# A graph-attention layer's edge loop: node biases added in part by VectorE, masked gathers left out, one tile in sixteen supers fetched row by row from SyncE

**Profile.** One profiled execution on the slowest core, in us unless ns is written; L12 is line 12 of the kernel. 1 busy time (PEld: TensorE's weight loads), 2 busy tenths in 40 slices (PEclk: granted clock), 3 DMA queues, 4 the chain that ended last, 5 costly groups with the idle time before them and its releaser, 6 DMA issues.

```text
span 2106.1 us, 37800 instructions
## 1 busy us (share of the span) xinstructions
PE 1599.5 (76%) x10024; PEld 1289.2 (61%) x10024; DVE 1006.6 (48%) x2244; ACT 438.4 (21%) x1194; POOL 1573.3 (75%) x1675
## 2 busy tenths in 40 slices
PE   6997777877777777777777777778777777777775
PEld 3666666666666666566666566566666565666664
DVE  5454544444444444454455455445444444544443
ACT  3442111112112111112112121111111121111111
POOL 7767777777777777777777777777777777777775
PEclk9999877677777778777787777777777777777776
DMA  7523333333333333333333333333333333333332
GB/s 176 136 74 86 95 94 89 94 89 94 94 88 93 94 89 94 92 89 93 93 90 94 93 93 89 93 94 93 88 93 88 94 93 91 90 93 94 87 87 64
DMA packets 240690, 197.28 MB, mean 94 GB/s; under 512 B 146758, under 2 KB 212506, under 8 KB 240462
## 3 DMA queue, kind: packets, MB, share of 16 engines
q0 software_dynamic: 53248, 106.54, 19.9%
q1 hardware_dynamic: 186675, 89.62, 16.2%
q10 hardware_dynamic: 664, 0.13, 0.1%
HBM read 179.67 MB, written 16.42 MB: 93 GB/s over the span
## 4 chain that ended last, share of the span: by engine, by line
SPq 45%; DMA 18%; issue 17%; POOL 8%; PE 8%; DVE 3%; ACTq 0%; ACT 0%; POOLq 0%; DVEq 0%
DMA out<-out_win 18%; SPq L315 16%; SPq L308 9%; SPq L312 9%; POOL acc L407 7%; SPq L324 6%; SPq L298 4%; PE bank_pair L884 4%; DVE out_win L789 2%; PE bank_pair L881 2%; POOL kv L407 1%; PE wide L868 1%; SPq L323 0%; PE bank_pair L938 0%; DMA attr<-in_edge_attr 0%
## 5 line engine op out<-in xcount | busy, mean ns | idle before, releaser
L407 POOL DMA_INDIRECT acc<-kv_table,idx_slot x1200 | 1132.7, 944 | 375.8 <-issue 361.2
L407 POOL DMA_INDIRECT kv<-kv_table,idx_slot x384 | 362.3, 943 | 117.7 <-issue 114.9
L789 DVE TENSOR_TENSOR out_win<-wide,x_win 128x64 f32<-128x64 f32 x208 | 46.7, 225 | 838.7 <-DMA out<-out_win 788.2
L930 PE MATMUL wide<-ident,attr 128*128 128x128 f32 x832 | 188.6, 367 | 235.5 <-DMA attr<-in_edge_attr 233.2
L938 PE MATMUL bank_pair<-w_edge,attrT 128*128 128x128 f32 x1664 | 361.7, 385 | 0.0
L938 PEld LDWEIGHTS bank_pair<-w_edge,attrT 128*128 128x128 f32 x1664 | 310.2, 279 | 73.8 <-issue 73.8
L988 PE MATMUL wide<-msg,onehot 128*64 128x64 f32 x1664 | 157.6, 245 | 224.4 <-DVE msg L769 223.7
L973 PE MATMUL bank_pair<-q_win,onehotT 128*128 128x128 f32 x1664 | 299.0, 340 | 0.2 <-issue 0.2
L988 PEld LDWEIGHTS wide<-msg,onehot 128*64 128x64 f32 x1664 | 127.8, 153 | 265.4 <-issue 234.7
L973 PEld LDWEIGHTS bank_pair<-q_win,onehotT 128*128 128x128 f32 x1664 | 286.8, 259 | 0.4 <-issue 0.4
L930 PEld LDWEIGHTS wide<-ident,attr 128*128 128x128 f32 x832 | 120.0, 181 | 264.6 <-DMA attr<-in_edge_attr 213.1
(11 more groups left out here) (100 smaller groups left out, 1350.8 us busy)
## 6 DMA issues: line engine op xcount, KB each, us to landing
attr<-in_edge_attr SPq DMA_DIRECT2D x208, 256.0 KB
acc<-kv_table,idx_slot POOLq DMA_INDIRECT x1200
q_win<-q_table SPq DMA_DIRECT2D x416, 16.0 KB
x_win<-in_x SPq DMA_DIRECT2D x416, 16.0 KB
out<-out_win SPq DMA_DIRECT2D x416, 16.0 KB
kv<-kv_table,idx_slot POOLq DMA_INDIRECT x384
kv_table<-kvq_out SPq DMA_DIRECT2D x10, 560.0 KB
q_table<-kvq_out SPq DMA_DIRECT2D x10, 280.0 KB
```

Of the source, the lines that this page charges most:

```text
L407: pool.indirect_dma_start(kv[k][:, t, :], None, kv_table, bass.IndirectOffsetOnAxis(idx_slot[k][:, t:t + 1], 0)).then_inc(kv_gathered[k], 16)
L930: last = nc.tensor.transpose(attrT_ps[:, g, :], attr[s].rearrange("p h g f -> p (h g f)")[:, 2 * g * F:2 * (g + 1) * F], ident[:])
```

**Old kernel.**

| | |
|---|---|
| median of 3 runs | 2107.68 us (2107.28 to 2108.73) |
| profiled execution, time and span | 2107.94 us, 2106.1 us |
| GpSimd busy | 1573.3 us (75%), 1,675 instructions |
| TensorE, VectorE, ScalarE busy | 1599.5 us (76%), 1006.6 us (48%), 438.4 us (21%) |
| the chain of waits by owner | SyncE's queue 45%, DMA 18%, issue 17%, GpSimd 8%, TensorE 8% |
| the chain by line | stores landing 18%; SyncE L315 16%, L308 9%, L312 9%; gathers L407 7% |
| where the chain passes from SyncE to GpSimd for good | about 1880 us |
| bias matmuls of the node projection (L881), 20 to 115 us | 28.7 us busy, 100 of them; TensorE busy 40.0 of 40 us from 60 to 100 us |
| drains of the projection by ScalarE (L479), same stretch | 50, 479 ns each |
| last K\|V store issued, first gather begun | 109.6 us, 114.0 us |

**Computes.**

```python
h = jnp.maximum(_layernorm(x, axis=-1), 0.0)
Qh = (h @ WQ + bQ).reshape(n, H, D)
Kh = (h @ WK + bK).reshape(n, H, D)
Vh = (h @ WV + bV).reshape(n, H, D)
Eh = (edge_attr @ WE + bE).reshape(-1, H, D)
score = Kh[src] * Qh[dst] * inv_sqrt_d * Eh
score = jnp.exp(jnp.clip(score.sum(-1, keepdims=True), -5.0, 5.0))
msg = Vh[src] * score
out = x + jax.ops.segment_sum(msg, dst, num_segments=n).reshape(n, H * D)
```

**Change tried.**

- Of each five pairs of node tiles (four for the early edges), pairs 1 and 3 get no bias matmul; VectorE adds the bias, spread once over the partitions, as it drains them. ScalarE drains the others.
- The last super's repeated edges are laid out by column, so that three of its tiles hold masked edges alone and aren't gathered (5 gathers instead of 8).
- In rounds 1 to 12 of 16 supers, tile 7 of slot 14 isn't gathered by GpSimd; SyncE fetches its 128 rows with single-row DMAs, ten behind the loads of each of the first 13 supers of the round, their numbers read into registers.
- ScalarE issues the attr loads, behind its copy of the transposed features. The window bases are read two at a time without a bounds check.

```diff
+REPEATED = OVERLAP - (G - 1) * P
+LAST_TILES = [(G - 1) * HALVES] + list(range(1, G * HALVES, HALVES))
...
+ROW_SLOT, ROW_TILE = 14, TILES - 1
+ROWS = 10
+ROW_TURNS = -(-P // ROWS)
...
+VECTOR_PAIRS = [1, 3]
+
+
+def pairs_kept(c, a=0):
+    by_vector = len(VECTOR_PAIRS) * c + sum(v < a for v in VECTOR_PAIRS)
+    return FIRST_PAIR[c] + a - by_vector, by_vector
...
+        def wait_kept(eng, c, a=0):
+
+            copied, added = pairs_kept(c, a)
+            eng.wait_ge(rows_copied, copied)
+            eng.wait_ge(rows_added, added)
...
+        def load_attr(eng, first_edge, s):
+            eng.dma_start(attr[s].rearrange("p h g f -> p h (g f)"),
+                          edge_attr[bass.ds(first_edge, SUPER), :].rearrange("(h p g) f -> p h (g f)", h=HALVES, g=G)
+                          ).then_inc(attr_loaded[s], 16)
+
+        def load_last_attr(eng, s):
+            eng.dma_start(attr[s][:, 0, :, :], edge_attr[TAIL:E - GROUP, :].rearrange("(g p) f -> p g f", p=P)).then_inc(attr_loaded[s], 16)
+            eng.dma_start(attr[s][:, 1, :, :].rearrange("p g f -> p (g f)"),
+                          edge_attr[E - GROUP:E, :].rearrange("(p g) f -> p (g f)", g=G)).then_inc(attr_loaded[s], 16)
+
+        def looped_tiles(k):
+            return [t for t in range(TILES) if k != ROW_SLOT or t != ROW_TILE]
+
+        def load_row_idx(eng, sup):
+            rows = src[bass.ds(sup * SUPER + GROUP, GROUP)].rearrange("(o p g) -> o p g", o=1, g=G)[:, :, G - 1]
+            with nc.allow_non_contiguous_dma("the sources of one tile"):
+                eng.dma_start(row_idx[:], rows).then_inc(row_idx_loaded, 16)
+
+        def row_numbers(eng, engine, i, k):
+            sup, row = UNROLL * i + ROW_SLOT, ROWS * k
+            if k == 0:
+                eng.wait_ge(row_idx_loaded, 16 * i)
+                eng.sem_inc(fetch_begun, 1)
+                eng.wait_ge(msg_done, sup - UNROLL + 1)
+                eng.sem_inc(fetch_begun, 1)
+            return nc.values_load_multi_w_load_instructions(
+                row_idx[:, row:min(row + ROWS, P)], engines=(engine,), min_val=0, max_val=N - 1,
+                skip_runtime_bounds_check_because="src holds row numbers of x")[1]
+
+        def fetch_rows(eng, k, nodes, part_of):
+            row = ROWS * k
+            for r in range(part_of[0], min(part_of[1], len(nodes))):
+                eng.dma_start(kv[ROW_SLOT][row + r:row + r + 1, ROW_TILE, :], kv_table[bass.ds(nodes[r], 1), :]).then_inc(rows_fetched, 16)
...
             def window_bases(sup):
-                return [sp.value_load(base_i[0:1, bass.ds(HALVES * sup + h, 1)], min_val=0, max_val=N - WINDOW) for h in range(HALVES)]
+                return nc.values_load_multi_w_load_instructions(
+                    base_i[0:1, bass.ds(HALVES * sup, HALVES)], engines=(mybir.EngineType.SP,), min_val=0, max_val=N - WINDOW,
+                    skip_runtime_bounds_check_because="clamped to 0 .. N - WINDOW on VectorE")[1]
...
-            def loads(sup, first_edge, k, store, first=False):
+            def loads(sup, k, store, first=False):
                 s = k % 2
                 if store:
                     done = window_bases(sup - STORE_LAG)
                     store_window(sup - STORE_LAG, s, 0, done[0], first)
                 base = window_bases(sup)
-                sp.wait_ge(attrT_done, sup - 1)
-                load_attr(first_edge, s)
                 sp.wait_ge(qe_done, sup - 1)
                 load_q(base, s)
...
+            def fetch(i, k):
+                if k < ROW_TURNS:
+                    nodes = row_numbers(sp, mybir.EngineType.SP, i, k)
+                    fetch_rows(sp, k, nodes, (0, ROWS))
+
             with sp.If(any_outside(sp) < 1):
+                load_row_idx(sp, UNROLL + ROW_SLOT)
+                for s in range(2):
+                    sp.wait_ge(kv_stored[s], 32 * (NCHUNK // 2))
                 for k in range(2, UNROLL):
-                    loads(k, k * SUPER, k, k >= STORE_LAG, k == STORE_LAG)
+                    loads(k, k, k >= STORE_LAG, k == STORE_LAG)
                 with sp.Fori(1, NITER - 1) as i:
                     for k in range(UNROLL):
-                        loads(UNROLL * i + k, (UNROLL * i + k) * SUPER, k, True)
+                        loads(UNROLL * i + k, k, True)
+                        fetch(i, k)
+                        if k == ROW_TURNS:
+                            load_row_idx(sp, UNROLL * (i + 1) + ROW_SLOT)
                 for k in range(UNROLL):
-                    sup = NSUPER - UNROLL + k
-                    loads(sup, sup * SUPER if sup < NSUPER - 1 else TAIL, k, True)
+                    loads(NSUPER - UNROLL + k, k, True)
+                    fetch(NITER - 1, k)
...
-            def gather(sup, k, slot_used):
+            def gather(sup, k, slot_used, cols=range(TILES)):
                 pool.wait_ge(idx_staged, sup + 1 - EARLY)
                 if slot_used:
                     pool.wait_ge(msg_done, sup + 1 - UNROLL)
 
                 pool.sem_inc(gather_begun, 1)
-                for t in range(TILES):
+                for t in cols:
                     pool.indirect_dma_start(kv[k][:, t, :], None, kv_table,
...
-                with pool.Fori(1, NITER) as i:
+                with pool.Fori(1, NITER - 1) as i:
                     for k in range(UNROLL):
-                        gather(UNROLL * i + k, k, True)
+                        gather(UNROLL * i + k, k, True, looped_tiles(k))
+                for k in range(UNROLL - 1):
+                    gather(NSUPER - UNROLL + k, k, True, looped_tiles(k))
+                gather(NSUPER - 1, UNROLL - 1, True, LAST_TILES)
...
+                    if a not in VECTOR_PAIRS:
+                        pair = FIRST_PAIR[c] + a
+                        act.wait_ge(rows_done, pair + 1)
+                        nc.scalar.copy(kvq_out[:, s, 2 * a:2 * a + 2, :],
+                                       node_ps[pair % NODE_BUFS][0:NP, :, 0:3 * F]).then_inc(rows_copied, 1)
...
+            def turned(sup, k, slot_used, ahead=True, last=False):
                 act.wait_ge(attrT_done, sup + 1)
                 if slot_used:
                     act.wait_ge(e_done, sup - 1)
                 nc.scalar.copy(attrT[k % 2][:], attrT_ps).then_inc(attrT_copied, 1)
+                if last:
+                    load_last_attr(act, k % 2)
+                elif ahead:
+                    load_attr(act, (sup + 2) * SUPER, k % 2)
...
+            def keep_bias():
+                dve.wait_ge(bias_spread, 1)
+                nc.vector.tensor_copy(b_kvq[:], idx_ps[:, 0:3 * F]).then_inc(bias_kept, 1)
+                dve.wait_ge(bias_kept, 1)
+
+            def add_rows(c, a):
+                s = c % 2
+                if c >= 2 and a == VECTOR_PAIRS[0]:
+                    dve.wait_ge(kv_stored[s], 32 * (c // 2))
+                    dve.wait_ge(q_stored[s], 32 * (c // 2))
+                pair = FIRST_PAIR[c] + a
+                dve.wait_ge(rows_done, pair + 1)
+                nc.vector.tensor_tensor(kvq_out[:, s, 2 * a:2 * a + 2, :], node_ps[pair % NODE_BUFS][0:NP, :, 0:3 * F],
+                                        b_kvq[0:NP, None, :].to_broadcast([NP, 2, 3 * F]), ALU.add).then_inc(rows_added, 1)
+
+            def add_edges(j, a):
+                if j in SLOT_AT and 2 * RW <= SLOT_AT[j] < 4 * RW and a == VECTOR_PAIRS[0]:
+                    dve.wait_ge(idx_turned, GQ if SLOT_AT[j] < 3 * RW else 2 * GQ)
+                pair = FIRST_PAIR[NCHUNK + j] + a
+                dve.wait_ge(rows_done, pair + 1)
+                nc.vector.tensor_tensor(kv[j][:, 2 * a:2 * a + 2, :], node_ps[pair % NODE_BUFS][:, :, 0:2 * F],
+                                        b_kvq[:, None, 0:2 * F].to_broadcast([P, 2, 2 * F]), ALU.add).then_inc(rows_added, 1)
...
-                nc.vector.memset(dst_rel[0:OVERLAP // G, FULL, :], -1.0).then_inc(masked, 1)
+                nc.vector.memset(dst_rel[:, FULL, 0:G - 1], -1.0).then_inc(masked, 1)
+                nc.vector.memset(dst_rel[0:REPEATED, FULL, G - 1:G], -1.0).then_inc(masked, 1)
...
+                if c >= 4:
+                    keep(c - 4, VECTOR_PAIRS[0])
...
+            def messages(sup, rounds, k, missing=0, fetches=None):
 
 
                 if rounds is None:
-                    dve.wait_ge(rows_copied, FIRST_PAIR[NCHUNK + k + 1])
+                    wait_kept(dve, NCHUNK + k + 1)
+                elif fetches is not None and k == ROW_SLOT:
+                    dve.wait_ge(kv_gathered[k], 16 * (TILES - 1) * fetches + 16 * TILES)
+                    dve.wait_ge(rows_fetched, 16 * P * fetches)
                 else:
-                    dve.wait_ge(kv_gathered[k], 16 * TILES * rounds)
-                stage_idx(sup + UNROLL, k)
+                    dve.wait_ge(kv_gathered[k], 16 * (TILES * rounds - missing))
+                if not missing:
+                    stage_idx(sup + UNROLL, k)
...
-                        pe.wait_ge(rows_copied, pair - NODE_BUFS + 1)
```

(147 more changed lines are left out.)

9 lines of the change are left out of this document (2 added, 7 removed).

**After the run.** Slower: a run takes 24.3% more time than it did.

The changed kernel takes 2619.78 us against 2107.48 us: a ratio of 1.2426 (95% interval 1.2407 to 1.2444), 24% slower, 512 us. The forecast was slower, 2200 us, and the time lies well above its range.

What follows compares the result with a forecast made beforehand. SyncE's in-order turn, lengthened by row fetches past GpSimd's pace, was to bound the kernel: 2090 us + 135 for longer turns - 25 for the opening and first, fetch-free supers = 2200 us, range 2077 to 2380.

Steps and rivals of the forecast that it cites:

- Which stream bounds: Main loop: GpSimd's gathers, 10.0 us per super, and SyncE's 9.32 us turn pace it; the added fetches make SyncE the slower.
- GpSimd's side: Gather stream: fifteen gathers less save 19 us, a shorter opening some 8 us, so it would end at 2080 us.
- What SyncE saves: SyncE's turn: 0.6 us from the attr issue and perhaps 1.5 us of gaps around the window bases, leaving about 7.25 us.
- The price of a row: Single-row DMAs on SyncE: 0.32 us each with register load, ten in 13 of 16 supers, 3.2 us a turn.
- its own slope: Forecast's sensitivity to the row price: each further 0.1 us per row costs some 155 us.
- That the fetch adds in full: Fetches behind SyncE's x load, which already waits for a store; two supers buffered, so they add to the turn: 10.45 us.
- The mean turn: SyncE per super: 10.45 us in 13 supers, about 8 in three, mean 10.0; 0.7 us more each, 135 us over 192.
- The range: Whole kernel time: 2077 to 2380 us around 2200 us, with the upper side called long.

**Why the direction was right and the size wrong.**

The main cause, stated outright: SyncE issues its transfers in one in-order stream that already took 9.3 us per super, and in 13 of 16 supers the change appends ten single-row fetches that cost it 5.5 us (1.7 us from the end of the x loads to the first row, 1.44 of them one load of ten row numbers; 3.9 us for ten rows at 0.40 us each). With all else changed but the fetch undone, the kernel took 2093.3 us; with the fetch alone added to the kernel before, 2995.1 us; with as many bytes from a fixed place in one DMA per turn instead of ten, and no row numbers read, 2078.1 us. The work that is taken from GpSimd, twelve gathers of 1.25 us, is worth 15 us; it is paid with 156 fetches of 5.5 us, 860 us of SyncE's time, less than half of which the cheaper turn absorbs.

Point by point:

- **Which stream bounds.** The forecast took GpSimd's gathers and SyncE's turn as two streams near balance, 10.0 and 9.3 us per super, so that SyncE's would take over with a small addition. Right: with the fetch SyncE holds 51% of the chain and GpSimd none; without it GpSimd holds 53% and SyncE 3%. The chain of the kernel before passes from SyncE to GpSimd at 1848 us and not at 1880, as was read; what SyncE would need less than GpSimd on the supers left changes by that from 15 to 17 us.
- **GpSimd's side.** An end near 2080 us was forecast had SyncE kept up: 15 gathers fewer at 1.25 us, and 8 us of opening. The run with one DMA per turn, in which it did keep up, took 2078.1 us; in the changed kernel the gathers began 9.6 us earlier (104.4 against 114.0 us).
- **What SyncE saves.** 2.1 us a turn were forecast from the attr loads moved away and the window bases read without a bounds check. The pieces in the trace fell from 2.67 to 1.34 us and from 1.68 to 1.06 us: 1.95 us. Right. Two numbers in one load take 478 ns; before, each took 268 ns and register instructions of 152 and 18 ns behind it.
- **The price of a row: the step that failed.** The forecast put 0.32 us on a row: 0.29 us for the DMA, from a small one in the trace, and 0.03 us for everything that brings the row number into it. Measured: 0.55 us. The DMA instruction itself was cheaper, 213 ns (0.29 wasn't the cheapest of the trace either: the bias vector issued just before took 0.26). What failed is the 0.03 us, which measured 0.34. An instruction's duration is not the pitch of a loop of them, that is the time from one start to the next: between two rows stand address instructions (37 and 29 ns in the trace, and the steps between them), which make the pitch 397 ns in the median. And the load of ten numbers takes 1.44 us in the mean, 0.14 us a row. That the kernel before paid 1.75 us between its x loads and the next store, where nothing but two reads of window bases stood, was in its trace and showed what a read costs: the forecast used it for what is saved, and not for what is added. By its own slope (155 us for each 0.1 us of a row) 0.55 us would have made 2200 + 2.3 x 155 = 2557 us.
- **That the fetch adds in full.** Forecast: it stands behind the x loads, which wait for a store to land, and only two supers are buffered. Right: added alone to the kernel before, the fetch lengthened the turn from 9.26 to 14.95 us, by 5.7 us. With the fetch put into that wait instead, the changed kernel took 2321.5 us, 298 us less, since 2.0 us of waiting per super were covered.
- **The mean turn.** 10.0 us forecast, 12.3 measured. Of the 2.3 us, 0.81 x 2.3 = 1.9 are the price of the rows; the rest is that turns without a fetch took 8.75 and not 8 us, and that the store in a fetch turn was found landed after 2.30 and not 2.09 us. Of the three turns without a fetch, one holds the DMA that loads the row numbers, 0.57 us, and one the jump back to the loop's head, behind which SyncE runs nothing for 2.6 us. 192 supers at 2.3 us are 440 us; the time missed by 420.
- **The range.** Its upper end, 2380 us, corresponds to 0.44 us per row. The text called the upper side long, and yet cut it below the measured price; a term that is worked out of the one nearest row, multiplied by 1,536, needed a wider side upward, where whatever was left out adds.

The Trainium skill, "DMA: Bandwidth & Descriptors", section "Issuing engines are not separate DMA queues", says that issuing from several engines only saves the sequencer time of starting a DMA, which is usually small beside the transfer. Here that time is the bound: 0.40 us of SyncE for 512 bytes, ten times in a turn. The issue of the attr loads, moved to ScalarE, took 0.39 us of SyncE's turn in the kernel before; no run here shows whether the transfers themselves changed.

TensorE's granted clock fell from 0.78 to 0.65 of full speed in the profiled runs. That isn't the cause: TensorE has 6% of the chain after, against 8% before, and the kernel before with the fetch alone added had the higher clock of the two slow kernels, 0.71, and took 2995 us.

What stays open: why the load of ten row numbers takes 0.96 us in one turn and 2.07 us in the next. The two kinds differ in where the ten numbers start (an even or an odd multiple of 40 bytes from the start of the tile with the row numbers) and in which of the two window buffers the turn uses; no run separates these. Had all of them been short, the 72 long ones would have cost 80 us less of SyncE's time (72 x 1.11, an estimate).

**What to carry to other kernels.**

Before work is moved to an engine that only issues, count its turn: how long its in-order stream takes per step, and how far that is from the step's pace; 0.7 us of room and 2 us saved can't take 5.5. Price the new instructions by their pitch, from start to start with address arithmetic and register reads, not by the duration of one; and look whether a duration has two values before taking its median. And if an issuing engine must take more, put it where that engine already waits for a transfer to land.

**What the runs showed of the hardware.**

- SyncE issues a DMA of one 512-byte row in 213 ns (225 in the kernel before with the fetch alone added), one of 64 rows in 470 to 550 ns; with a row number from a register the pitch is 397 ns.
- SyncE reads one number from SBUF into a register in 268 ns, two in one instruction in 478 ns (0.64 to 0.84 us directly behind the single-row DMAs), eight in 0.54 us, ten in 0.96 or 2.07 us by turns.
- Ten rows in one DMA cost 0.54 us of SyncE, ten single-row DMAs 3.86 us, without the reading of their numbers.
